# One attention and expert-FFN kernel: new TensorE order, a split last attention stage, and a plain store of the last group

### Which function is being tuned?

```python
# x: 32 sequences x 32 tokens x 512 features
x = x + attn(cond(x, subject))      # cond: a 32x32 matrix for each sequence, over the tokens
x = x + ffn(cond2(x, language))
# cond:  einsum('bct,bcd->bdt', x, weights[subject])
# attn:  q, k, v = cond @ wq, wk, wv; 32 heads of 16 features; RoPE on q and k;
#        causal softmax(q k^T / 4) v; then @ wo
# cond2: base = x @ W^T; logits = x @ Wr^T + 5 at the language's expert
#        top 2 of 8 experts, softmax of the two -> gates
#        base + 2 * sum over experts of gate * (x A_e^T) B_e^T   (rank 16)
# ffn:   t = x[:, perm]; 16 heads of 32 features: up to 128, gelu, down to 32;
#        out = t[:, argsort(perm)]
```

### What does the change do?

1. Start: the gathered conditioning weights signal one semaphore for each tile, and VectorE builds the first group's blocks for one tile at a time.
2. TensorE order: the conditioning of group g+2 moves from the start of iteration g+1 to just ahead of the output projection of group g; the value products stand between the K, V and FFN matmuls in pairs of chunks; in the last group the first tile's value products stand ahead of the experts' LoRA. The value products' PSUM banks come from ring S. `vz` has three buffers instead of two.
3. Last attention group: VectorE makes two of the four copies of each half tile of `pbd`, and the second tile's blocks lie in `kbd`, which GpSimd zeroes. The order on VectorE and ScalarE is another one in this group.
4. Last group's FFN result: split to high and low halves in `y2`, multiplied by a permutation matrix `unperm` that VectorE builds by comparing a row of column numbers (a new input of 128x512) with `perm`, added to the attention's result from PSUM, and stored by two plain DMAs. The first three groups still use indirect adds.

```diff
 # sync: stores
-            for g in range(G):
+            for g in range(G - 1):
...
+            for i in range(2):
+                at = slice(2 * i, 2 * i + 2)
+                wait_read(sp, Fi(G - 1, "UN", i))
+                sp.dma_start(out_d[G - 1][:, at, :], xt[:, (G - 1) % 2, at, :]).then_inc(d_out[G - 1], 16)
 # gpsimd
+            def kbd_zeros(t):
+                wait_full(pool, S_scores(G - 1, 2 * t + 1))
+                pool.memset(kbd[:, t, :, :, :], 0.0).then_inc(kbd_zero, 1)
...
-            add_rows(G - 1)
 # tensor
             def cond(g, t):
                 pe.wait_ge(d_x[g], 16)
-                pe.wait_ge(wbd_ready, g + 1)
+                pe.wait_ge(wbd_ready, g + 2 if g else t + 1)
...
+            def unpermute(half, i):
+                it = Fi(G - 1, "UN", i)
+                if half == 0:
+                    wait_free(pe, it)
+                wait_read(pe, S_down(G - 1, half))
+                for h in range(2):
+                    o = 2 * i + h
+                    for c in (2 * half, 2 * half + 1):
+                        for part in range(2):
+                            last = pe.matmul(bank(it)[:, N * h:N * h + N], unperm[:, c, P * o:P * o + P],
+                                             y2[:, part, c, :], start=(h == 0 and c == 0 and part == 0),
+                                             stop=(h == 1 and c == KC - 1 and part == 1), skip_group_check=True)
...
                 if g:
-                    if more:
-                        cond(g + 1, 0)
-                        cond(g + 1, 1)
                     scores(g, 0)
...
                 if more:
                     qk(g + 1, "wq", Q, 1)
+                else:
+                    for c in range(KC):
+                        pv(g, 0, c)
                 if g:
                     experts_lora(g - 1, 0)
                     experts_lora(g - 1, 1)
...
                 elif more:
                     qk(g + 1, "wk", K_, 0)
                     ffn_up(g - 1, 0)
+                    pv(g, 0, 0)
+                    pv(g, 0, 1)
                     qk(g + 1, "wk", K_, 1)
                     ffn_up(g - 1, 1)
+                    pv(g, 0, 2)
+                    pv(g, 0, 3)
+                    v(g + 1, 0)
                     ffn_down(g - 1, 0)
                     ffn_down(g - 1, 1)
-                    v(g + 1, 0)
-                    for c in range(KC):
-                        pv(g, 0, c)
+                    v(g + 1, 1)
+                    pv(g, 1, 0)
+                    pv(g, 1, 1)
                     ffn_down(g - 1, 2)
                     ffn_down(g - 1, 3)
-                    v(g + 1, 1)
-                    for c in range(KC):
-                        pv(g, 1, c)
+                    pv(g, 1, 2)
+                    pv(g, 1, 3)
                 else:
                     ffn_up(g - 1, 0)
-                    pv(g, 0, 0)
-                    pv(g, 0, 1)
                     ffn_up(g - 1, 1)
+                    pv(g, 1, 0)
+                    pv(g, 1, 1)
                     ffn_down(g - 1, 0)
                     ffn_down(g - 1, 1)
-                    pv(g, 0, 2)
-                    pv(g, 0, 3)
-                    for c in range(KC):
-                        pv(g, 1, c)
+                    pv(g, 1, 2)
+                    pv(g, 1, 3)
                     ffn_down(g - 1, 2)
                     ffn_down(g - 1, 3)
+                if g + 2 < G:
+                    cond(g + 2, 0)
+                    cond(g + 2, 1)
                 wo_proj(g, 0)
                 wo_proj(g, 1)
...
+            for half in range(2):
+                for i in range(2):
+                    unpermute(half, i)
 # scalar, probs_block
-                for b in range(BT):
+                for b in range(BT if g < G - 1 else 2):
 # scalar, order
-                    if more:
-                        cond_hi(g + 1, 0)
-                        cond_hi(g + 1, 1)
...
                 x1_out(g, 0)
+                if g + 2 < G:
+                    wait_full(sc, Fi(g, "WO", 1))
+                    cond_hi(g + 2, 0)
                 x1_out(g, 1)
+                if g + 2 < G:
+                    cond_hi(g + 2, 1)
...
-            y_out(G - 1, 0)
-            y_out(G - 1, 1)
+            y_his(0)
+            y_his(1)
 # vector
+            def first_blocks(t):
+                ve.wait_ge(d_wg[t], 16)
+                for b in range(BT):
+                    i = ve.tensor_scalar(wbd[:, t, b, :], wg[:, t, :], con("seq")[:, b:b + 1], None, ALU.mult)
+                i.then_inc(wbd_ready, 1)
...
+            def probs_half(t, i):
+                ve.wait_ge(turned, 4 * (G - 1) + 2 * t + i + 1)
+                if t:
+                    ve.wait_ge(kbd_zero, i + 1)
+                else:
+                    wait_pv(ve, 8 * (G - 1) + 2 * i - 3)
+                for b in range(2, BT):
+                    at = slice(T * b, T * b + T)
+                    last = ve.tensor_copy(pbd_of(G - 1, t, i)[at, :, b, :], pT(2 * t + i)[at, :, :])
+                last.then_inc(pbd_v, 1)
...
+                if g and not more:
+                    max_shift(g, 0)
+                    max_shift(g, 1)
+                    logits_out(g - 1)
+                    sums(g, 0)
+                    sums(g, 1)
+                    gates_top(g - 1)
+                    turn(g, 0)
+                    turn(g, 1)
+                    max_shift(g, 2)
+                    gates_out(g - 1)
+                    probs_half(0, 0)
+                    probs_half(0, 1)
+                    max_shift(g, 3)
+                    gate_h(g - 1)
+                    sums(g, 2)
+                    sums(g, 3)
+                    o_lo(g, 0)
...
+            unpermuter()
+            y_lo(0)
+            y_lo(1)
+            add_ffn(0)
+            add_ffn(1)
```

More of the change, by code:

```diff
@@ L77, in constants, with build @@
     return c
-def build(nc, x, xT, who, wcond, wq, wk, wv, wo, w2b, wr, wa, up, down, perm, consts, rows, out):
+def build(nc, x, xT, who, wcond, wq, wk, wv, wo, w2b, wr, wa, up, down, perm, consts, cols, rows, out):
     ctx = ExitStack()
@@ L107, in build @@
         kbd = sb("kbd", [P, GT, KC, BT, HG * T])
-        vz = sb("vz", [P, GT, NH // 2, 3 * HD])
+        vz = sb("vz", [P, 3, NH // 2, 3 * HD])
         pr = sb("pr", [P, 5, NH // 2, T])
@@ L141, in build @@
         attn = xc
+        col_no = xs[:, 0, 0, :]
+        unperm, y2 = WT["wq"][:, 0, :, :], xc
         def rot_of(g, i):
@@ L149, in ropes_to, with pbd_of @@
             return 4 * g + i if g else min(i + 1, 3)
+        kbd_pbd = [kbd[:, i, :, :, :].rearrange("p c b k -> p (c b k)").rearrange("p (h b t) -> p h b t", b=BT, t=T)
+                   for i in range(2)]
+        def pbd_of(g, t, i):
+            return kbd_pbd[i] if (g, t) == (G - 1, 1) else pbd[:, i, :, :, :]
         def pT(i):
@@ L172, in build @@
         unused = cut(G)
+        permf = cut(KC)
         L, eq, cand, oh1, oh2 = (cut(GT, E) for _ in range(5))
@@ L193, in A, with S_at, PVi @@
             return "A", 8 * g + k
+        def S_at(g):
+            return 8 * g - 2 if g else 0
         def S_scores(g, i):
-            return "S", 4 * g + 2 * max(0, g - 1) + i
+            return "S", S_at(g) + i
+        def PVi(g, t):
+            return "S", S_at(g) + 4 + (2 if g else 1) * t
         def S_down(g, h):
-            return "S", 4 * min(g + 2, G) + 2 * g + h
+            return "S", S_at(g + 1) + (5 + 2 * h if g + 1 < G else h)
         F_AT = {}
@@ L213, in f_ffn, with vz_of @@
             f_fill(*((g, "UP", r, j) for r in range(2) for j in range(4)))
[L215 to L220, removed]
+        for _g in range(G):
+            if _g:
+                f_ffn(_g - 1)
+            f_fill((_g, "WO", 0), (_g, "WO", 1))
         f_ffn(G - 1)
+        f_fill((G - 1, "UN", 0), (G - 1, "UN", 1))
         def Fi(*name):
             return "F", F_AT[name]
-        def PVi(g, t):
-            return A(G, t) if g == G - 1 else Fi(g, "PV", t)
+        def vz_of(g, t):
+            return vz[:, (GT * g + t) % 3, :, :]
         def prep(name, k=0):
@@ L304, in build @@
         d_x1 = [sem(f"d_x1_{g}") for g in range(G)]
-        d_up, d_dn, d_wg, d_wgs = sem("d_up"), sem("d_dn"), sem("d_wg"), sem("d_wgs")
+        d_up, d_dn, d_wgs, d_wg = sem("d_up"), sem("d_dn"), sem("d_wgs"), [sem(f"d_wg{t}") for t in range(GT)]
         w_hi, w_lo, wo_lo = sem("w_hi"), sem("w_lo"), sem("wo_lo")
@@ L313, in build @@
         rows_ready = sem("rows_ready")
+        d_cols, unperm_ready, y_hi = sem("d_cols"), sem("unperm_ready"), sem("y_hi")
         xc_hi = sem("xc_hi")
@@ L321, in build @@
         pbd_zero, pbd_a, pv_done = sem("pbd_zero"), sem("pbd_a"), sem("pv_done")
+        pbd_v, kbd_zero = sem("pbd_v"), sem("kbd_zero")
         o_hi = sem("o_hi")
@@ L349, in _ @@
             sp.dma_start(raw["wq"][:, 2:4, :], wq_rows[:, 2:4, :]).then_inc(d_wq2, 16)
-            sp.wait_ge(d_wg, 16 * GT)
+            for t in range(GT):
+                sp.wait_ge(d_wg[t], 16)
```

(154 more changed lines are left out.)

### What did one profiled run look like?

How to read it: one execution, slowest core, us unless ns; L and a number is a source line. 1 busy time by engine, 2 the same in 40 slices (tenths; PEclk the granted TensorE clock), 3 DMA queues, 4 the chain that set the end, 5 groups by cost and what they waited for, 6 DMA issues and landing times.

```text
span 250.2 us, 5702 instructions
## 1 busy us (share of the span) xinstructions
PE 205.5 (82%) x2404; PEld 176.3 (70%) x2404; DVE 147.8 (59%) x309; ACT 119.0 (48%) x199; POOL 120.0 (48%) x94
## 2 busy tenths in 40 slices
PE   0579997999699999995999999949994828987910
PEld 0579956997598999674988997739883615976500
DVE  3547999968757979681377794832688402235000
ACT  3271537744232238793161379651515995133720
POOL 8258959788700059698200396983003322500054
PEclk9999999999999999998899999998998895999995
DMA  7799823000013000003341000024200003320024
GB/s 235 213 358 344 282 64 107 3 0 3 1 48 125 0 3 3 3 3 42 42 128 45 3 0 0 3 27 59 88 3 0 1 0 45 45 84 0 3 25 59
DMA packets 11273, 15.60 MB, mean 62 GB/s; under 512 B 2320, under 2 KB 7088, under 8 KB 11248
## 3 DMA queue, kind: packets, MB, share of 16 engines
q1 hardware_dynamic: 8224, 11.65, 14.0%
q0 software_dynamic: 2736, 3.57, 9.3%
q10 hardware_dynamic: 288, 0.01, 0.1%
HBM read 10.91 MB, written 4.33 MB: 61 GB/s over the span
## 4 chain that ended last, share of the span: by engine, by line
PE 60%; DVE 14%; ACT 12%; issue 7%; POOL 2%; DMA 2%; POOLq 1%; ACTq 0%; DVEq 0%
PE ps_F L504 8%; PE ps_A L504 8%; PE ps_F L506 7%; PE ps_F L505 7%; PE ps_A L506 7%; PE ps_A L505 7%; ACT pbd L802 7%; PE ps_F L596 3%; PE ps_F L676 3%; PE ps_A L531 3%; PE ps_S L578 2%; ACT act L884 2%; POOL out L453 2%; ACT xc L802 2%; DVE xc L1005 2%
## 5 line engine op out<-in xcount | busy, mean ns | idle before, releaser
L461 POOL TENSOR_TENSOR pr<-pr,small 128x512 f32<-128x512 f32 x16 | 16.5, 1046 | 66.3 <-DVE small L1090 66.3
L802 ACT ACTIVATE pbd<-pr 32x512 f32<-32x512 f32 x64 | 40.2, 628 | 9.8 <-DVE pr L1096 5.0
L453 POOL DMA_INDIRECT out<-y,row_at x16 | 25.1, 1571 | 39.8 <-ACT y L802 36.1
L504 PE MATMUL ps_F<-xc,woT 128*128 128x256 f32 x64 | 19.7, 307 | 6.1 <-DVE xc L1005 6.1
L433 POOL TENSOR_TENSOR kbd<-kr,cst 128x512 f32<-128x512 f32 x16 | 20.7, 1318 | 2.7 <-PE ps_F L513 2.6
L418 POOL TENSOR_TENSOR rot<-rot,cst 128x512 f32<-128x512 f32 x14 | 18.1, 1292 | 7.7 <-DVE rot L1046 7.7
L1068 DVE TENSOR_TENSOR kbd<-kr,cst 128x512 f32<-128x512 f32 x16 | 19.9, 1280 | 2.4 <-POOL kr L422 2.4
L504 PE MATMUL ps_A<-xc,wqT 128*128 128x256 f32 x64 | 18.9, 296 | 2.7 <-DVE xc L1005 2.7
L505 PE MATMUL ps_F<-xc,woT 128*128 128x256 f32 x64 | 19.2, 300 | 0.0
L506 PE MATMUL ps_F<-xc,woT 128*128 128x256 f32 x64 | 19.1, 299 | 0.0
L802 ACT ACTIVATE x<-xt 128x512 fp32r<-128x512 f32 x8 | 5.0, 631 | 28.9 <-DVE xt L1108 28.9
(11 more groups left out here) (149 smaller groups left out, 606.0 us busy)
## 6 DMA issues: line engine op xcount, KB each, us to landing
xs<-in_x SPq DMA_DIRECT2D x4, 512.0 KB, 6.4
xt<-in_xT SPq DMA_DIRECT2D x4, 512.0 KB, 3.5
out<-xt SPq DMA_DIRECT2D x4, 512.0 KB, 3.7
pbd<-in_L_attn_wq SPq DMA_DIRECT2D x2, 512.0 KB, 4.7
act<-in_L_attn_wk SPq DMA_DIRECT2D x1, 1024.0 KB, 5.5
act<-in_L_attn_wv SPq DMA_DIRECT2D x1, 1024.0 KB, 8.2
act<-in_L_attn_wo SPq DMA_DIRECT2D x1, 1024.0 KB, 8.2
x<-in_L_cond_A SPq DMA_DIRECT2D x1, 256.0 KB, 9.8
```

What stands on the lines that cost most here:

```text
L453: pool.indirect_dma_start(out=out, out_offset=bass.IndirectOffsetOnAxis(ap=row_at[:, g, c:c + 1], axis=0), in_=y[:, c, :], in_offset=None, ...
L461: pool.tensor_tensor(pr[:, i, :, :], pr[:, i, :, :], mx[:, i, :].unsqueeze(2).to_broadcast([P, NH // 2, T]), ALU.mult).then_inc(normed, 1)
L504: pe.matmul(dst, hi_l, hi_r, start=start, stop=False, skip_group_check=skip)
L802: return sc.activation(dst, src, ACT.Copy)
```

### How long did it take before?

| | before |
|---|---|
| time, median of 3 | 252.77 us |
| profiled execution: its own time, and its span | 251.96 us, 250.2 us |
| PE busy (share of the span) | 205.5 us (82%) |
| DVE busy | 147.8 us (59%) |
| ACT busy | 119.0 us (48%) |
| POOL busy | 120.0 us (48%) |
| mean granted TensorE clock | 0.952 |
| 168.0 to 212.7 us (last attention group): PE, DVE, ACT busy | 34.95, 20.78, 24.00 us; clock 0.85 |

### What was predicted before the run?

The prediction took TensorE, busy for 82% of the span, as the bound. Its terms, 1 + 4 + 1 + 7 + 2 = 15 us, of which it took 14, gave 239 us, with a range of 234 to 247.

### What happened to the run time?

The kernel now needs 6.3% less time.

The changed kernel takes 237.72 us (median of four runs, 236.02 to 239.66); the kernel before, 252.83 us. The ratio is 0.9368, 95% interval 0.9295 to 0.944. The profiled execution took 238.87 us, its span is 237.0 us and its mean granted TensorE clock 0.978 (before 0.952).

The account below looks back on a forecast made before the run.

Parts of the forecast that it names:

- 1 us at the start: Start: with a semaphore per tile, half the conditioning runs while the second tile's blocks are made; 1 us gained.
- 5 us in the middle groups: Middle groups: conditioning ahead of the output projection, counted as 4 us, and value products spread between FFN matmuls, 1 us.
- 7 us in the last attention stage: Last attention group: VectorE makes half the pbd copies, first tile done before the experts' LoRA; 7 us net of later gates.
- 2 us in the tail: Tail: four serial scatter-adds become copies, subtractions, 32 matmuls, an addition and plain stores landing in 3.7 us; about 2 us less.
- 1 us of caution: Whole kernel: of the 15 us summed only 14 were taken, because some waits will only move.
- The conditioning of group g+2 fills the wait for the low half of the attention result: Middle groups: conditioning fills two of the output projection's three waits, up to 2.0 us each; 3 to 4 us gained.
- Value products spread between FFN matmuls: Middle groups: spreading them takes away half of their 2.3 us of waits for the probabilities; 1 us gained.
- the later gates: Last attention group: the gates come some 3 us later on VectorE, set against the gain there.
- the forecast's case for a slower kernel: VectorE bounds the last group, reordered ScalarE copies cancel the middle's gain, TensorE's clock falls further: 255 us; chance of slower 0.05.

### Why the prediction came out as it did

The prediction was 239 us with a range of 234 to 247 us, made of 1 us at the start, 5 us in the middle groups, 7 us in the last attention stage and 2 us in the tail, less 1 us of caution. The kernel takes 237.72 us. That the total came out so near is in part luck: two of its steps were off by 2 and 3 us, the start, whose sign was wrong, and the last attention stage, and a middle that gave 2 us more, a tail that gave 1.3 us more and the 1 us of caution made up for most of it.

**The main cause: waits of TensorE are filled with other work or shortened, and the store at the end is shorter.** TensorE ran the same 1,440 matmuls in the middle groups in 118.4 us that it had run in 125.4 us, and its idle time there fell from 8.4 to 2.5 us. With the conditioning and the order of the value products put back the kernel took 241.95 us, 4.2 us more than the changed one. With the whole last attention stage put back it took 242.94 us, 5.2 us more. With the scattered store put back it took 240.76 us, 3.0 us more. These three are 12.4 us of the 15.1 us gained; in the ratios to the kernel before they are 5.8 of 6.3 points. What is left is inside the intervals, of about 1 point each, and was not attributed.

**"The conditioning of group g+2 fills the wait for the low half of the attention result: 3 to 4 us."** Right. It filled two waits of 2.0 us each; the third, where no conditioning is left to fill it, grew from 2.0 to 2.5 us. With the conditioning alone put back both waits returned (1.60 and 2.02 us) and the kernel took 241.10 us, 3.4 us more.

**"Value products spread between FFN matmuls: 1 us."** Not seen in the time: with that order alone put back the kernel took 237.76 us. In the traces the change took away all 2.3 us of waits for the probabilities in the middle groups, and with the order put back the middle grew by 2.2 us; in that one trace a last stage at a higher clock (0.91 against 0.87), 2.3 us shorter, stood against it.

**"The last attention stage: 7 us."** The mechanism was right and the size was not: the traces show 3.9 us, and the kernel with the stage put back took 5.2 us more. With half of the copies on VectorE, the waits of TensorE for the block-diagonal probabilities fell from 6.5 to 0.5 us, and its wait for the gated LoRA input fell from 3.2 to 1.4 us (the first line is of the kernel before, the second of the changed one):

```profile
PE ps_F L504 <- DVE hg L1178: 3.2, 1, 3.2
PE ps_F L537 <- DVE hg L1287: 1.4, 1, 1.4
```

That is 7.8 us. Against it stand 4.5 us of waits that this stage did not have: 2.5 us for the gates, 1.2 us for the PSUM bank of the earlier group's FFN result, and 0.8 us in two waits of the up products for ScalarE. TensorE's idle time in the stage fell from 9.7 to 6.4 us, by 3.3 us. So the step that was mis-sized is this term: the forecast named the later gates, some 3 us, yet its 7 us is more than the 6.5 us of waits that it started from, so that the new waits were in effect not taken off. Nor did it name the one for the bank.

The clock gave almost nothing: its mean was 0.85 in this stage before and is 0.87 after. In the changed kernel it was 0.57 from 192 to 200 us, near the lower of its two levels (1.2 GHz for most of that time, against 2.4 GHz):

```profile
186.00:192.00 6.00, 4.03 (x60) 3.06 (x50) 5.62 (x13) 4.07 (x8) 2.06 (x2) 1.00 0.00 0
192.00:200.00 8.00, 7.76 (x84) 5.58 (x88) 1.65 (x4) 5.99 (x12) 0.00 (x0) 0.57 0.01 2
```

In the six microseconds ahead of the fall TensorE was busy for only 4.03 us, and the 2.5 us for the gates had ended shortly before, at 184 us. VectorE was busy for 5.62 of these 6.00 us: for this part of the stage it had become the bound, as the forecast's case for a slower kernel said. What a higher clock is worth here shows in the kernel with the conditioning put back: its last stage has the same instructions and took 36.7 us at a mean clock of 0.95, against 40.8 us at 0.87, and 3.1 of these 4.1 us are matmul time. The Trainium skill, in "TensorE: Matmul & The Clock Gate", section "What's actually happening", says that the engine's default is the throttled state and that activity releases it. The trace agrees in kind: the low stretches stand behind gaps. But in these traces a gap of one length does not always have one cost: a wait of 2.45 us ahead of one output projection cost no clock, and one of 2.5 us ahead of the same projection in another kernel did. No run held TensorE busy through the gaps, so how many microseconds a full clock would give is open.

**"At the start the first half of the conditioning runs while the second tile's blocks are made: 1 us."** Wrong in sign. TensorE started at 9.94 us in the changed kernel, against 9.10 us before, and at 9.3 to 10.4 us in five more kernels with this start. Two things stood in the way. First, there was little to run ahead of: the rows of the two gathers were ready to use nearly together, and in the kernel before the blocks of both tiles took only 0.74 us (start us, us, engine, line):

```profile
8.21 0.74 DVE L1030 TENSOR_SCALAR wbd<-wg,cst 128x64 f32<-128x64 f32 x4 [1.03 <-DMA wg<-in_L_cond_weights,idx]
```

Second, the change moved a GpSimd memset of 1.8 us from ahead of the gathers to behind them, where it met VectorE's eight small operations: they took 2.0 to 2.5 us in four of these traces, and in all five of the further kernels TensorE started 0.25 or 0.26 us after the memset's end (in one, at 10.39 us after 10.14 us). With the memset moved away they took 1.26 us and TensorE started at 9.0 us, which gains 0.1 us on the kernel before. The changed kernel's own trace is another case: its rows landed late, at 9.12 us, for a reason that was not settled. The forecast did not look at what GpSimd would do at that time. The Trainium skill, "SBUF — State Buffer", section "Who interferes with whom", says that VectorE in a two-port mode and GpSimd contend for one shared pair of ports and that one of them is fully blocked; it counts `tensor_scalar` among the operations that can enter such a mode. The traces agree: VectorE's eight operations took 2.51 us where the memset met them and 1.26 us without it, and the longest of them lasted 2.01 us with it and 0.24 us without it. No run shows in which mode they ran. The two rows give the shortest, median and longest of the eight in ns, first with the memset, then without:

```profile
L1093 DVE TENSOR_SCALAR wbd<-wg,cst x8: 222/1571/2014, 8.2 to 10.5; 128x32 f32<-128x32 f32 x8
L1102 DVE TENSOR_SCALAR wbd<-wg,cst x8: 232/232/240, 8.2 to 9.2; 128x32 f32<-128x32 f32 x8
```

**"The tail: 2 us."** Somewhat low: 3.3 us in the traces, and the kernel with the scattered store put back took 3.0 us more. The four adds on GpSimd begin 1.87 us apart (228.34, 230.21, 232.07, 233.93 us), which is 7.2 us from the first one's start to the last one's end. The 32 matmuls, the addition and the issue of the stores take 4.02, 0.69 and about 0.4 us. The two plain stores landed 2.2 us after their issue, where the forecast took 3.7 us from stores of twice their size:

```profile
out<-xt SPq DMA_DIRECT2D x2, 256.0 KB, 2.2
```

### What carries over to other kernels?

Independent work that is already in the loop is best placed ahead of the one instruction whose input makes a round over two other engines; moving the conditioning there gave 3.4 us for no new instruction. When a stage is sped up by giving one engine's work to another, add up the waits for what that other engine now makes later: here they took back 4.5 of 7.8 us. When an instruction of GpSimd is moved, look at what VectorE does in its new place. Where an order of work changes TensorE's gaps, read the granted clock of the later stretches too, since a gain in one stretch can be taken back, or hidden, by the clock in the next.

### What did the runs show of the hardware?

- The same stretch of matmuls, in the same order, took 34.37 us of TensorE time at a mean granted clock of 0.87 and 31.24 us at 0.95. Which gaps bring the clock down differed from one kernel to the next: the wait ahead of the output projection of group 2 did so in the changed kernel (2.5 us, clock 0.59 and 0.56 after it) and did not in the kernel with the conditioning put back (2.45 us). Over the output projections of groups 0 to 2 in all eight traces, five waits of 1.56 to 1.60 us ahead of one cost no clock, and of nine waits of 1.94 to 2.48 us six were followed by a low clock (a projection of about 7.4 us in place of 5.7 to 5.9 us) and three were not.
- A GpSimd memset of 128x2048 fp32 took 1.8 us whether or not VectorE ran beside it; VectorE's eight 128x32 multiplications took 2.51 us where they began 0.14 us ahead of it, 1.26 us alone, and 1.32 us where it ended 0.78 us after they began. In five traces TensorE's first matmul on these blocks began 0.25 or 0.26 us after the memset's end.
- Four indirect accumulating DMAs of 128 rows each start 1.87 us apart on GpSimd, and in the kernel with the scattered store put back the span went on for 3.5 us after the last one's instruction ended (233.93 + 1.56 = 235.49 us, span 239.0 us).
